# Token weights of a vision tower's patch embedding fetched in four transfers instead of six

**Profiler page.** One profiled execution on the slowest core, in us unless ns is written; L12 is line 12 of the kernel. 1 busy time (PEld: TensorE's weight loads), 2 busy tenths in 40 slices (PEclk: granted clock), 3 DMA queues, 4 the chain that ended last, 5 costly groups with the idle time before them and its releaser, 6 DMA issues.

```text
span 141.2 us, 2513 instructions; the slowest of 8 cores (138.5 to 141.2 us)
## 1 busy us (share of the span) xinstructions
PE 124.8 (88%) x949; PEld 95.2 (67%) x949; DVE 68.5 (48%) x200; ACT 61.0 (43%) x181; POOL 27.5 (20%) x39
## 2 busy tenths in 40 slices
PE   7999869989998999999999998996977858799960
PEld 2343537745854589899999993983566746489950
DVE  0047743533564463111020115465899999438762
ACT  3053321641635158541706600589868874022110
POOL 1011005303301500000000001005999640100001
PEclk9999999999999999999999999997799999999995
DMA  3799999999999999999840000000000000000000
GB/s 92 161 294 295 293 251 292 247 312 378 279 359 347 330 329 296 232 218 223 200 132 0 5 0 0 0 0 5 0 0 0 5 0 0 5 0 0 0 0 28
DMA packets 5181, 19.78 MB, mean 140 GB/s; under 512 B 969, under 2 KB 1618, under 8 KB 4466
## 3 DMA queue, kind: packets, MB, share of 16 engines
q1 hardware_dynamic: 5170, 19.63, 48.9%
HBM read 19.53 MB, written 0.10 MB: 139 GB/s over the span
## 4 chain that ended last, share of the span: by engine, by line
PE 45%; issue 18%; DVE 10%; DMA 9%; POOL 8%; ACT 4%; SPq 4%; POOLq 0%; ACTq 0%
PE bank L339 44%; DMA late<-in_tok_w 9%; POOL w L1350 5%; DVE w L1198 3%; SPq L307 2%; POOL rstd L1299 2%; DVE w L1210 1%; ACT early L793 1%; DVE st L975 1%; SPq L306 1%; ACT early L804 1%; POOL w L1345 1%; DVE h L980 1%; DVE pmT L1059 0%; PE bank L517 0%
## 5 line engine op out<-in xcount | busy, mean ns | idle before, releaser
L339 PE MATMUL bank<-const-bfloat16-1.0 128*128 128x512 bf16 x77 | 23.4, 433 | 0.9 <-PEq L1453 0.8
L1299 POOL TENSOR_TENSOR rstd<-ve,half_neg 128x1 f32<-128x1 f32 x7 | 3.9, 564 | 75.9 <-DVE ve L985 64.4
L830 ACT ACTIVATE he<-bank,cst 128x128 f32<-128x128 f32 x48 | 13.2, 374 | 12.5 <-PE bank L339 12.5
L339 PE MATMUL bank<-h2T,w 128*128 128x128 f32 (+1 forms) x192 | 18.6, 281 | 0.0
L339 PEld LDWEIGHTS bank<-h2T,w 128*128 128x128 f32 (+1 forms) x192 | 17.2, 189 | 1.2 <-issue 0.2
L339 PE MATMUL bank<-w,cst 128*128 128x128 f32 x96 | 13.6, 287 | 4.6 <-DVE w L1210 4.4
L1350 POOL TENSOR_TENSOR w<-b_sb,w 128x512 f32<-128x512 f32 x12 | 15.1, 1280 | 11.7 <-ACT b_sb L874 11.6
L339 PE MATMUL bank<-w,he 128*128 128x192 f32 x96 | 16.1, 326 | 0.0
L339 PEld LDWEIGHTS bank<-w,cst 128*128 128x128 f32 x96 | 11.5, 191 | 6.8 <-DVE w L1210 6.8
L339 PEld LDWEIGHTS bank<-w,he 128*128 128x128 f32 x96 | 15.5, 190 | 0.0
L1198 DVE TENSOR_TENSOR_SCAN w<-bank,w 128x512 f32<-128x512 f32 x12 | 14.6, 1219 | 1.7 <-POOL w L1350 1.7
(11 more groups left out here) (215 smaller groups left out, 158.8 us busy)
## 6 DMA issues: line engine op xcount, KB each, us to landing
w<-in_w SPq DMA_DIRECT2D x4, 1152.0 KB, 26.3
w<-in_w1a SPq DMA_DIRECT2D x4, 768.0 KB, 23.2
late<-in_tok_w SPq DMA_DIRECT2D x6, 480.0 KB, 9.7
late<-in_f SPq DMA_DIRECT2D x2, 864.0 KB, 26.2
w<-in_w1b SPq DMA_DIRECT2D x4, 384.0 KB, 23.4
qkv_w<-in_qkv SPq DMA_DIRECT2D x2, 432.0 KB, 16.8
f_w<-in_f SPq DMA_DIRECT2D x1, 864.0 KB, 28.1
xdt_wT<-in_xdt_wT SPq DMA_DIRECT2D x1, 576.0 KB, 14.2
```

The costliest lines, as they stand in the source:

```text
L339: return nc.tensor.matmul(o, l, r, start=first, stop=last)
L830: ins = act.activation(he[e % len(he)][:, m, :], HID[unit % len(HID)][:, k * T:(k + 1) * T], ACT.Gelu, bias=b1[:, e * HM + m:e * HM + m + 1])
L1299: G.tensor_tensor(rstd[:, n:n + 1], ve[:, n:n + 1], half_neg[:, n:n + 1], ALU.pow).then_inc(rstd_ready, 1)
```

**Starting point.**

| what | value |
|---|---|
| three runs, median (lowest, highest) | 144.8 us (143.48, 158.16) |
| the profiled execution's own time | 143.17 us |
| its span on the slowest core (core 3), all cores | 141.2 us, 138.5 to 141.2 |
| TensorE busy | 124.8 us (88%) |
| VectorE, ScalarE, GpSimd busy | 68.5, 61.0, 27.5 us |
| token weights: 6 transfers of 480 KB, median from issue to landing | 9.7 us |
| ring weights: 1 transfer of 144 KB, issue to landing | 11.3 us |
| share of the chain that ended last: TensorE, transfers, of which token weights | 45%, 9%, 9% |

**Reference program.**

```python
def _L0_tok_ref(x, ln_gamma, ln_beta, w, b):
    # x and its four copies shifted by one pixel are cut into 16x16 patches: 3840 values a token
    ...
    normed = (tokens - mean) * jax.lax.rsqrt(var + LN_EPS) * ln_gamma + ln_beta
    return jnp.einsum('bnd,de->bne', normed, w) + b

h = _L0_tok_ref(x, ...)
h = _layernorm(h + _L0_attn_ref(h, ...), axis=-1)
h = _layernorm(h + _L0_ffn_ref(h, ...), axis=-1)
h = _layernorm(h + _L1_attn_ref(h, ...), axis=-1)
h = _layernorm(h + _L1_ffn_ref(h, ...), axis=-1)
```

**Modification.** Chunks 1 and 2 come in one transfer and chunks 3 and 4 in another (960 KB each, 7,680 bytes a partition). Chunk 0 and chunk 5 keep their own, and the ring stays ahead of chunk 5. Both chunks of a pair are waited for through the pair's one semaphore. All that reads the weights is as before.

```diff
-        tokw_in = [signal(f"tokw_in{n}") for n in range(OWN + 1)]
+        first_in, pair1_in, pair3_in, last_in, ring_in = (signal(n) for n in (
+            "first_in", "pair1_in", "pair3_in", "last_in", "ring_in"))
+        tokw_in = [first_in, pair1_in, pair1_in, pair3_in, pair3_in, last_in, ring_in]
...
-            for k in range(OWN):
-                if k == OWN - 1:
-                    sp.dma_start(wring[:, :, :], d["tok_ring"]).then_inc(tokw_in[OWN], 16)
-                sp.dma_start(wown[:, k, :, :], d["tok_w"][:, k, :, :]).then_inc(tokw_in[k], 16)
+            for a, b in ((0, 1), (1, 3), (3, 5), (5, 6)):
+                if b == OWN:
+                    sp.dma_start(wring[:, :, :], d["tok_ring"]).then_inc(ring_in, 16)
+                sp.dma_start(wown[:, a:b, :, :], d["tok_w"][:, a:b, :, :]).then_inc(tokw_in[a], 16)
```

**Forecast.** The prediction took transfers to bound the first 20 us. The pair at 15.8 plus TensorE's 4.3 us ends at 20.1, 0.3 us later than 19.8; it gave 144.4 us, range 142.9 to 145.8, without showing the sum.

**After the run.** Slower: a run takes 0.79% more time than it did.

| | before | after |
|---|---|---|
| median of 12 runs (lowest, highest) | 143.46 us (142.74, 158.16) | 144.65 us (143.64, 146.12) |
| ratio after to before, 95% interval | | 1.0079 [1.0052, 1.0106] |
| profiled execution: time, span of the slowest core | 143.17, 141.2 us | 146.12, 144.2 us (core 6) |

The change costs 0.8%, about 1.1 us, clear of the measurement's noise. The ratio is of the fast runs alone, without the executions that ran long (157.52 and 158.16 us before, 146.12 us after). Times of single cores in the profiled execution of after run from 139.4 to 144.2 us; core 6 alone is over 142.1.

A forecast was written before the change was run, and what follows sets the result against it.

The forecast's parts named there:

- Bytes and order set the landing of chunk 5: First 20 us, weight transfers: the change moves no bytes and no place in the queue; what follows hangs on chunk 5.
- The two issues saved: Transfer issues in the first 20 us: two are removed, but they precede the wait and don't set the landing.
- Longer rows make the transfers faster, by 0.4 us up to the second pair: Chunks 1 to 4, 1.97 MB: 6.0 us at 329 GB/s against 6.4 at 308; pair lands at 15.8, chunk 5 about 19.4.
- The 329 GB/s that the forecast took: Rate of the same full engines where the longer-rowed expert weights come, against 308 GB/s in the first 20 us.
- TensorE's order behind the pair sets the step, and not chunk 5: Chunk 3's beta matmuls to the end of the ring's take 4.3 us; begun at 15.8, they end at 20.1.
- TensorE had 1.1 us of slack, so that 0.3 us would be lost: TensorE ahead of chunk 5: 1.1 us slack; step 0.3 us later than 19.8, or 0.7 if longer rows gain nothing.
- VectorE is ready, seven additions end in time: VectorE behind the second pair: seven additions for chunks 3 and 4 end before TensorE's part does.
- The clock as the way to the other side: TensorE's clock falls in the wait for the second pair until the embedding is done: 147.8 us; slower by over 2%, chance 0.07.
- the 3 us feared: Loss up to the embedding's end if TensorE's clock falls, some 3 us together with the 0.7 us, giving 147.8 us.
- the 0.3 us of its own working: Embedding step: TensorE's order ends at 20.1 us, 0.3 us later than 19.8, passed through to the end at its own size.

**Why the prediction was wrong.**

**The cause of the outcome.** TensorE and VectorE work through the chunks in fixed orders. In both orders work on chunks up to 2, and on chunk 3, stood behind the wait for chunk 3; before, it could be done while chunk 4 was in flight. With chunk 3 delivered together with chunk 4, as the second pair, all of it came after chunk 4's landing. 3.57 us of TensorE's work then lay between that landing and the place where chunk 5 is wanted, 1.62 us more than before on core 3 and 1.24 us more on the mean of the cores. Two measurements show it. With the six transfers of before and only the waits put together in pairs, an average core lost 0.81 us of the 0.88 us that the change cost it beside it. With the long transfers kept and both engines' orders rearranged so that less stood behind the second pair, the time was 1.0003 [0.9967, 1.0039] of the time before, against 1.0076 for the change as made. How much of the loss on the slowest core, the one that is timed, is from the order alone stays partly open, as said below.

**Bytes and order set the landing of chunk 5: right, as far as seen.** It was taken up at 18.24 us on the mean of the cores before, and at 18.25 after, though the means of all nine profiled executions run from 17.35 to 18.90. The two issues saved, 0.43 us each, show no gain there.

**Longer rows make the transfers faster, by 0.4 us up to the second pair: wrong.** With rows twice as long, the eight cores moved 298 GB/s each from 12 to 16 us where they had moved 308, and chunk 4 (the pair) was taken up at 15.73 us on the mean against 15.45. Counted from chunk 0, which is the same transfer in both kernels, that is 6.12 and 6.42 us in two executions of the changed kernel, 6.24 before, and 5.92 and 6.54 in two with six transfers and paired waits: no gain beyond the spread. The 329 GB/s that the forecast took was one stretch of one core; with the same weights in both kernels that core moved 282 in the execution after. The Trainium skill, "DMA: Bandwidth & Descriptors", section "Bandwidth", advises batches of 1 MiB and more for three quarters of the peak, measured on one core with transfers issued from GpSimd. A step from 480 to 960 KB goes the way of that rule; here, with all eight cores loading and the transfer engines already full, it brought nothing.

**TensorE's order behind the pair sets the step, and not chunk 5: right.** Its size was off: the forecast took 4.3 us from the pair to the end of the ring's part. The traces show 3.57 us to the start of that part, and the ring's beta matmuls cost next to nothing more when those of chunk 5 follow without a gap (14 matmuls in 0.85 us, where 10 took 0.84).

**TensorE had 1.1 us of slack, so that 0.3 us would be lost: the step that failed.** Slack is the time by which TensorE was ready for chunk 5 ahead of its landing. It was read on the slowest core, where chunk 5 landed latest of all, at 19.79 us. Counted from the time at which TensorE reached the ring's beta matmuls before to chunk 5's being taken up, the eight cores had slacks of 0, 0.87, 0.22, 1.63, 0.09, 1.20, 0.05 and 0 us, 0.5 on the mean. The means of the cores add up: 1.24 us more work behind the landing, 0.28 us for the pair being taken up later than chunk 4 had been, 0.20 us for the one core whose clock fell (1.6 us on one of eight), less 0.51 us of slack, makes 1.21 us; h, the embedding's result, was 1.20 us later. Landings of chunk 5 differ by up to 2.8 us from core to core and change from one execution to the next.

**VectorE is ready, seven additions end in time: wrong.** 13 additions stood behind the pair: VectorE interleaved chunk 2 with chunk 3, so that three of chunk 2's four waited with it, and chunk 5's three followed. They took 4.75 us without a gap. With the embeds of chunks 0 and 1 ahead of chunk 3's beta matmuls, TensorE was through sooner and waited up to 0.90 us for VectorE, and h came 6.55 us after the pair where it had been 6.67. So VectorE's chain was nearly as long as TensorE's, and the average core kept its loss (0.67 us, against 0.65 us for the paired waits alone beside it). It went only when both orders were changed.

**The clock as the way to the other side: it happened, but is not the usual loss.** After idling 1.73 us for a late pair, one core ran at 0.50 of full speed and lost 1.6 us; its span was 144.2 us where the others had 139.4 to 142.1. The Trainium skill, "TensorE: Matmul & The Clock Gate", Part 1, has the gate as two states, 1.2 and 2.4 GHz, and the granted clock of 0.50 in this stretch agrees. The seven other cores stayed at 1.00 from 12 to 24 us and had their loss all the same. The forecast took the wait to hardly move the clock; that held for most cores, and it was not the 3 us feared where it failed. The wait's length alone does not say where it fails: with only chunks 3 and 4 in one transfer a core waited 2.11 us and stayed at 1.00.

**What stays open.** The time is that of the slowest core, and there the paired waits with six transfers gave only about half of the loss: 1.0042 against 1.0076, or 141.98 us for the slowest core's span against 142.37 (noise 0.10 each), with the average core 0.07 us apart. Long core spans were commoner with the change (5 of 88 over 142.5 us, against 1 of 96 with the paired waits). With only chunks 3 and 4 in one transfer, long spans went with a low mean clock (nine of 80, at 0.966 to 0.972, all 142.5 us or more), which points to falls of the clock; but four of the five long spans of the change had a mean clock of 0.983 to 0.985, which many ordinary cores have, and only a profiled execution shows where in the span a clock fell. Which share of this half is the clock and which a wider spread of landings is not known. With the long transfers kept and both orders rearranged, none of 96 was over 142.5 us on the same chip.

**The sum.** The 144.4 us forecast lay near the 144.65 measured by luck. The forecast's time before was the median of three runs, 144.8 us, one of which had taken 158.16; twelve runs give 143.46. With 144.8 and the 0.3 us of its own working it would be 145.1, and how it came to 144.4 is not said. Against before, no change that matters was forecast, and 0.8% slower was measured.

**What to carry to other kernels.**

Before chunks are merged into one transfer, list what every consumer has in its fixed order behind the first chunk's wait: that work moves behind the last chunk's landing, on each engine, and an order that interleaves neighbours across the merged boundary makes it longer. Read slack against a landing on all cores, and not on the slowest one alone: here it was the slowest because its last landing was latest, and so it had the most slack. In this kernel merging cost nothing measurable once the orders were cut to the same pieces as the transfers (1.0003), but with the transfer engines already full it gained nothing either.

**What the runs showed of the hardware.**

Beta matmuls of two chunks without anything between them were cheaper than apart: 10 matmuls of 192 columns took 0.77 us from their start to the next matmul's (14.88 to 15.65), and 20 in a row 1.10 us (16.15 to 17.25, with the embeds first), where twice 0.77 would be 1.54. With it, taking two embeds of 0.85 us together out of the chain shortened it by 1.27 us (3.57 to 2.30): 0.85 and the 0.44 us saved here make 1.29.
